# The row of biases that opens each tile's sums: one float32 row, or three bf16 parts added by one bf16 product

### What does this kernel compute?

```python
edge_index = jnp.stack([src, dst])
xn = _layernorm(x, axis=-1)
x = x + _L0_gnn_ref(xn, edge_index, edge_weight, W, b, gamma, beta) + _L0_mix_ref(xn[None], Wq, Wkv, Wproj, bproj)[0]
x = x + _L0_ffn_ref(_layernorm(x, axis=-1)[None], ...)[0]

# _L0_gnn_ref, a graph convolution
agg = jax.ops.segment_sum(norm[:, None] * h[src], dst, num_segments=N_NODES) + (dinv * dinv)[:, None] * h
h = agg + b
h = (h - mu) * jax.lax.rsqrt(var + EPS) * gamma + beta
return jax.nn.relu(ALPHA * h + (1.0 - ALPHA) * x)      # ALPHA = 0.5

# _L0_mix_ref, linear attention over all nodes
attn = jnp.einsum('bhnd,bhde->bhne', q, context) * D_inv[..., None]
out = jnp.einsum('bnc,oc->bno', out, Wproj) + bproj

# _L0_ffn_ref: 16 experts, the two best of each node, then a layer norm
```

### What does the change do?

The two bias vectors are split once, between two of the first turns, into three bf16 parts that lie on partitions 0, 32 and 64 of `bias_parts`; `bias_rows` holds 1.0 on these three partitions and 0.0 on all others. Each tile's opening product is then 128 rows of bf16 by 128x512 of bf16, in place of one row of float32.

```diff
-FIRST_AREA, SECOND_AREA = 5772, 4408
+FIRST_AREA, SECOND_AREA = 5772, 4424
...
+        bias_parts, bias_rows = mixed.take(2 * D, dt=BF16), mixed.take(P, dt=BF16)
...
+            def split_bias():
+
+                of, left = m.vecs[:, V_BETA:V_BETA + 2 * D], x2.rearrange("p a d -> p (a d)")
+                c.add(dve.memset(bias_rows, 0.0))
+                c.add(dve.tensor_copy(bias_parts, of))
+                c.wait()
+                for row in (0, 32, 64):
+                    c.add(dve.memset(bias_rows[row:row + 1], 1.0))
+                c.add(dve.tensor_tensor(left, of, bias_parts, ALU.subtract))
+                c.wait()
+                c.add(dve.tensor_copy(bias_parts[32:64], left[32:64]))
+                c.add(dve.tensor_copy(bias_parts[64:96], left[64:96]))
+                c.wait()
+                c.add(dve.tensor_tensor(left[64:96], left[64:96], bias_parts[64:96], ALU.subtract))
+                c.wait()
+                c.add(dve.tensor_copy(bias_parts[64:96], left[64:96]))
...
             turn(-3, 1)
             turn(-2, 0)
+            split_bias()
             dve.wait_ge(attend_mm, 1)
...
-                nc.tensor.matmul(sum_ps[k][:], m.ones[0:1, :], m.vecs[0:1, V_BETA:V_BETA + 2 * D], start=True, stop=False)
+                nc.tensor.matmul(sum_ps[k][:], bias_rows, bias_parts, start=True, stop=False)
```

### What did one profiled run look like?

How to read it: one execution, slowest core, us unless ns; L and a number is a source line. 1 busy time by engine, 2 the same in 40 slices (tenths; PEclk the granted TensorE clock), 3 DMA queues, 4 the chain that set the end, 5 groups by cost and what they waited for, 6 DMA issues and landing times. The chain is left out here.

```text
span 1654.3 us, 31446 instructions
## 1 busy us (share of the span) xinstructions
PE 1426.0 (86%) x7980; PEld 1177.0 (71%) x7981; DVE 1019.5 (62%) x3831; ACT 505.2 (31%) x1397; POOL 1018.4 (62%) x1070
## 2 busy tenths in 40 slices
PE   7998997787888969877887888785799999999996
PEld 4777875576666758756666667563699999988975
DVE  7986575273764827637575187277655555565658
ACT  3564321121121202211211121112444444444424
POOL 2207777777777777777777777750355454545547
PEclk9999999989798978997999879976999999999998
DMA  7465433333333333333333333328432232254267
GB/s 240 155 206 152 140 106 106 105 106 106 106 105 104 106 105 105 106 106 105 105 105 104 106 106 106 105 84 161 153 124 73 95 102 96 91 181 130 72 233 283
DMA packets 109679, 206.06 MB, mean 125 GB/s; under 512 B 24800, under 2 KB 60384, under 8 KB 109568
## 3 DMA queue, kind: packets, MB, share of 16 engines
q0 software_dynamic: 48240, 131.91, 26.7%
q1 hardware_dynamic: 53456, 63.10, 12.3%
q10 hardware_dynamic: 7872, 9.70, 1.8%
HBM read 171.03 MB, written 33.60 MB: 124 GB/s over the span
## 5 line engine op out<-in xcount | busy, mean ns | idle before, releaser
L141 POOL DMA_INDIRECT ring<-table,src x782 | 747.1, 955 | 301.8 <-issue 220.5
L1204 PE MATMUL bank<-ring,work 128*128 x1756 | 437.0, 404 | 110.9 <-SPq L528 104.0
L1204 PEld LDWEIGHTS bank<-ring,work 128*128 128x128 f32 x1756 | 345.0, 200 | 190.9 <-issue 143.2
L1745 ACT ACTIVATE one<-bank,b 128x128 f32<-128x128 f32 x424 | 155.9, 368 | 218.5 <-PE bank L1772 193.3
L1772 PEld LDWEIGHTS bank<-one,w 128*128 128x128 f32 x1696 | 205.7, 192 | 8.2 <-issue 2.2
L1691 POOL DMA_INDIRECT spread<-y,to_x x109 | 108.4, 995 | 164.3 <-DVE y L1844 79.3
L1772 PE MATMUL bank<-one,w 128*128 128x128 f32 x1696 | 206.8, 275 | 1.5 <-issue 1.0
L1780 PE MATMUL bank<-w,one 128*128 128x256 f32 x848 | 201.3, 380 | 5.3 <-DVE y L1844 5.3
L736 DVE TENSOR_SCALAR work<-work 128x128 f32<-128x128 f32 x686 | 185.1, 363 | 2.0 <-DVE work L733 0.2
L754 DVE TENSOR_SCALAR work<-work,dst,w 128x128 f32<-128x128 f32 x192 | 57.2, 359 | 198.1 <-PE bank L1204 153.7
L1780 PEld LDWEIGHTS bank<-w,one 128*128 128x128 f32 x848 | 152.8, 190 | 23.2 <-ACT one L1745 4.8
(11 more groups left out here) (289 smaller groups left out, 2102.0 us busy)
## 6 DMA issues: line engine op xcount, KB each, us to landing
w<-in_w SPq DMA_DIRECT2D x32, 512.0 KB, 4.7
ring<-table,src POOLq DMA_INDIRECT x782, 2.8
got<-spread SPq DMA_DIRECT2D x11, 1024.0 KB, 9.6
work<-in_x_cols SPq DMA_DIRECT2D x27, 256.0 KB
rows<-xn SPq DMA_DIRECT2D x1, 6272.0 KB, 24.8
out<-xn SPq DMA_DIRECT2D x12, 512.0 KB, 6.3
work<-in_x_cols ACTq DMA_DIRECT2D x15, 256.0 KB
x<-in_x SPq DMA_DIRECT2D x4, 896.0 KB, 9.6
```

What stands on the lines that cost most here:

```text
L141: return pool.indirect_dma_start(out=m.ring[:, b % RING, :], out_offset=None, in_=a.table, in_offset=bass.IndirectOffsetOnAxis(ap=m.src[:, ...
L1204: last = nc.tensor.matmul(agg, hot[:, k, :], two[:, k, :], start=False, stop=False)
L1745: act.activation(hT[:, fc, :], up_ps[fc], ACT.Relu, bias=b1[:, fc, bass.ds(i * SLOTS + slot, 1)]).then_inc(h_ok, 1)
```

### How long did it take before?

| | before |
|---|---|
| median of three runs | 1659.16 us (1657.06 to 1660.77) |
| profiled execution | 1656.13 us, span 1654.3 us |
| TensorE matmul busy | 1426.0 us (86%) |
| VectorE busy | 1019.5 us (62%) |
| GpSimd busy | 1018.4 us (62%) |
| ScalarE busy | 505.2 us (31%) |
| gathers of line 141 | 782, from 121.9 us to 1105.9 us |
| bias products of line 1211 | 98 instructions, median 692 ns, from 250.2 us to 1106.0 us |

### What was expected?

GpSimd's gathers were taken to pace the stage; three final bias products save 3.2 us, about 2.5 after the clock's give-back, taking 1659.16 us to 1656.7 us. Range, 8 times in 10: 1653.0 to 1660.5 us.

### Faster or slower?

Change in run time: -0.31%.

| | before | after |
|---|---|---|
| median (15 runs each) | 1657.03 us (1652.09 to 1663.5) | 1651.98 us (1647.44 to 1654.91) |
| profiled span | 1654.3 us | 1650.9 us |
| TensorE matmul busy | 1426.0 us | 1384.8 us |
| TensorE's waits for landed rows, 230 to about 1112 us | 98.6 us | 133.7 us |

The ratio after to before is 0.9969, with a 95% interval from 0.9958 to 0.9979; on 1657 us that is a gain of 3.5 to 7.0 us. With more runs the kernel before has a median of 1657.03 us, 2.1 us under the 1659.16 us of the three runs that stood ahead of the prediction.

A forecast was written before the change was run, and what follows sets the result against it.

The forecast's parts named there:

- the stage is paced by the gathers: Bias-product stage: GpSimd sends a gather about every 1.25 us; for 46 of 49 tiles, TensorE's shorter products only lengthen waits.
- the split is hidden: Splitting the biases costs VectorE about 4 us, once, before a 512-column copy; the gather ring's 32 slots should hide it.
- The strongest way to the slower side: TensorE, held up at 226 us by the split, frees slots too late and gathers pause: up to 1663 us; slower 0.09.
- the gain of 2.5 us: Three bias products between 1084.21 and 1115 us save about 3.2 us, of which about 2.5 us remain.
- The products: Three bias products at the stage's end, one at the lower clock, save about 1.5 + 0.85 + 0.85 = 3.2 us.
- The clock: After TensorE resumes at 1084.21 us, the clock returns at the same moment as before, giving back half of 1.5 us.
- the base: Whole-run time of the kernel before the change that the forecast started from: 1659.16 us, the median of three runs.

### Why the direction was right and the size was not

**The main cause.** The gain comes from three of the 49 products, those that TensorE does after its last wait for gathered rows. From TensorE's first product after a 6 us wait for ScalarE (at 1084 us before, 1086 after) to the closing product of the last tile (below: the last stretch), the kernel took 30.66 us before and 26.23 us after, 4.43 us less, out of a measured gain of 5.05 us (interval 3.5 to 7.0). Parts of the change were measured in kernels that also assert the bounds of loaded register values; with this assertion alone the kernel before takes 1660.65 us, with a last stretch of 31.51 us. With the bf16 product on the last three tiles alone the stretch took 25.94 us and the run 1657.25; with it on the first 46 tiles alone the stretch took 31.64 us and the run 1660.37. No gain from the 46 could be told from nothing, though the whole change, 1655.40 us with the assertion, is 1.85 us faster than the three tiles alone, within the noise.

**Right: the stage is paced by the gathers.** I had said that for 46 tiles the shorter product only becomes waiting. TensorE did 41 us less work and waited 35 us more for landed rows (98.6 to 133.7 us), and GpSimd still spent 984 to 985 us from its first to its last gather. TensorE's mean granted clock from 330 to 1060 us fell from 0.89 to 0.87 with it, which I had not foreseen; with the bf16 product on the first 46 tiles alone it is 0.87 as well, and that run is no slower than its base.

**Right: the split is hidden.** The strongest way to the slower side was that the split of the biases would hold TensorE up until the gathers pause for want of free slots in their ring of 32; it did not come. VectorE spent 4.1 us on the split (224.67 to 228.73 us), and TensorE's wait there grew from 0.8 to 4.4 us. But GpSimd's waits for TensorE stayed at 0.3 us each, so that the ring never ran full, and the kernel that has the split and the change on 46 tiles took 1660.37 us where the kernel with neither took 1660.65 (both with the assertion).

**Wrong: the gain of 2.5 us.** I forecast that the three products would bring 2.5 us, and gave 0.32 to what came, a run faster by more than 0.2%. The place of the gain was right and its size was not. Let W be the work of the last stretch at 2.4 GHz and c the time that it spends at 1.2 GHz before the clock comes back; work done meanwhile goes half as fast, so the stretch lasts W + c/2. Two terms of my sum were too small.

- *The products.* I took the duration of the float32 product (two instructions in the profile, 1.12 us, and 2.07 at 1.2 GHz) less an estimated 0.25 and 0.5 for the bf16 one, which made 2.45 us of W. From the start of the product ahead to the start of the second one behind, the place of the bias product shrank from 1.93 to 0.90 us at 2.4 GHz, 1.03 us and not 0.85, for each of two tiles, and from 3.61 to 1.74 us at 1.2 GHz, which is 0.94 of W and not 0.75. The durations had left out what a one-row product does to its neighbours: with all 128 rows in use and float32 kept, the same distance was 1.54 us at 2.4 GHz, and with bf16 in one row 1.20. This term is 3.0 us.
- *The clock.* I assumed that it would return as long after the resumption as before and give half of the first saving back. It returned after 5.3 us in place of 8.2, which is worth (8.2 - 5.3) / 2 = 1.4 us, where I had put nothing.

Together 4.4 us, which is what the stretch shows; the other 0.6 us of the 5.05 are within the noise of the whole times. The two terms also fit the other kernels: with c/2 taken off the measured stretch, W is 26.5 to 26.6 us in the three kernels with the one-row float32 product there, and 23.5 to 23.6 us in the three with the changed one. The clock term goes with the rows: in the four profiled kernels whose bias products in the last stretch have one row, float32 or bf16, 2.4 GHz came back 8.2, 8.9, 9.9 and 10.2 us after TensorE resumed; in the four with 128 rows, of either type, after 4.8, 5.2, 5.3 and 6.1 us. These are single profiles of each kernel, but the two sets do not meet, and the float32 product over 128 rows, which at 1.2 GHz lasts 1.91 us and so is nearly as long as the slow product, is in the early set, while the bf16 product of one row is in the late one. The term's size is less sure than its sign, as each set spreads over 1.3 to 2.0 us: from the means of the two sets, 9.3 and 5.35 us, it would be an estimated 2.0 us. Why one row holds the clock down longer stays open.

**Wrong as well: the base.** The forecast stood on 1659.16 us, the median of three runs; over 15 runs it is 1657.03. Of the 4.7 us by which the time (1651.98) undercut the forecast (1656.7), 2.1 are this and 2.6 the gain, and together they carried it out of the range that began at 1653.0.

**The length of the two products.** "FP8 and Floating Point Precision" of the Trainium skill, section "TensorE Precision Notes", says that true float32 takes four passes through the array. "TensorE: Matmul & The Clock Gate" of the Trainium skill, section "Back-to-back issue gap", gives an isolated gap of N / 2.4 + 2.5 ns from one product to the next at the higher clock, some 216 ns for 512 columns, and so, as an estimate from the two pages of the Trainium skill, about 0.86 us for four passes. The traces agree: 0.21 us from the start of the bf16 product to the next (1102.16 to 1102.37), and 0.86 us for the float32 product over 128 rows (1101.63 to 1102.49). The one-row float32 product took 1.05 us (1102.53 to 1103.58 in the kernel before), 0.19 us more than the full one.

### What carries over to other kernels?

In a stage that a DMA stream paces, price a shorter product only where TensorE no longer waits for the stream: here that was 3 of 49 products, and the tail in which TensorE waited for no transfer is where the gain that could be shown was. Measure such a product from the start of the one before it to the start of the one after, since a product with one row of 128 in use also stretches its neighbours (at 2.4 GHz from 0.25 to 0.34 us the one ahead and from 0.43 to 0.54 us the one behind, start to start). When TensorE resumes from a wait at 1.2 GHz, look at what it does first, and read the time at the lower clock as a term of its own, worth half its length: here 8.2 us before and 5.3 after.

### What did the runs show that I had not expected?

- One row in use kept TensorE at 1.2 GHz longer after a wait than 128 rows did, whatever the type: 8.2 to 10.2 us against 4.8 to 6.1 us, over eight profiles. Full rows of the float32 product shortened the last stretch by 3.43 us (31.51 with one row, 28.08 with 128), more than bf16 in one row did (28.78, 2.73 us less), though each is one profile and the whole times cannot part the two.
- At 2.4 GHz a one-row float32 product of 512 columns took 1.05 us to the start of the next product, and the same product over 128 rows 0.86 us: adding 127 rows made it quicker.
- Asserting the bounds of loaded register values cost 0.17% (0.07 to 0.26) of the whole run, for the kernel before. In one profile each, its last stretch was 0.85 us longer with the assertions (2.4 GHz came back after 9.9 us in place of 8.2, and half of the difference is 0.87), and that of the changed kernel 0.36 us longer; this is no more than the scatter of the clock's return within a set, so that where the 0.17% arises is not shown.
